# The output projection's weights in sixteen loads spread over attention, in place of one

**Trace summary.** One profiled execution on the slowest core, in us unless ns is written; L12 is line 12 of the kernel. 1 busy time (PEld: TensorE's weight loads), 2 busy tenths in 40 slices (PEclk: granted clock), 3 DMA queues, 4 the chain that ended last, 5 costly groups with the idle time before them and its releaser, 6 DMA issues. The chain is left out here.

```text
span 2038.3 us, 55132 instructions
## 1 busy us (share of the span) xinstructions
PE 1935.4 (95%) x21382; PEld 1184.9 (58%) x21382; DVE 1234.5 (61%) x3284; ACT 932.2 (46%) x1969; POOL 1421.2 (70%) x1627
## 2 busy tenths in 40 slices
PE   4799989999999999999999999999969998999998
PEld 3466656666666666666666666666634443444443
DVE  6587558757866875886687588668625552121221
ACT  4355645555655555565555556555632211121110
POOL 1599979989999998999899899999930001131221
PEclk8799999999999999999999999999989999999999
DMA  6233263223224322322522332242246620000000
GB/s 205 58 66 46 46 158 65 46 50 76 44 53 87 61 46 55 71 46 51 98 51 46 59 66 46 51 81 52 38 155 227 217 83 1 16 5 21 5 16 21
DMA packets 301572, 136.79 MB, mean 67 GB/s; under 512 B 248336, under 2 KB 285456, under 8 KB 299792
## 3 DMA queue, kind: packets, MB, share of 16 engines
q1 hardware_dynamic: 301328, 133.43, 28.5%
HBM read 49.48 MB, written 25.17 MB: 37 GB/s over the span
## 5 line engine op out<-in xcount | busy, mean ns | idle before, releaser
L789 POOL TENSOR_TENSOR pl<-p 128x512 f16<-128x512 f32 (+3 forms) x1280 | 1136.3, 919 | 108.2 <-ACT p L637 107.0
L637 ACT ACTIVATE p<-a_ps 128x512 f32<-128x512 f32 (+3 forms) x1280 | 674.3, 532 | 606.1 <-PE a_ps L570 384.4
L704 DVE TENSOR_REDUCE mpart<-a_ps 128x1 f32<-128x512 f32 x768 | 514.2, 685 | 117.6 <-PE a_ps L554 114.7
L586 PE MATMUL a_ps<-v,p 128*128 128x65 f16 x4352 | 527.7, 193 | 14.9 <-POOL pl L789 11.3
L588 PE MATMUL a_ps<-v,p 128*128 128x64 f16 x4352 | 530.1, 194 | 0.0
L590 PE MATMUL a_ps<-v,pl 128*128 128x65 f16 x4352 | 526.9, 192 | 0.0
L586 PEld LDWEIGHTS a_ps<-v,p 128*128 128x128 bf16 x4352 | 412.1, 97 | 121.6 <-issue 16.8
L588 PEld LDWEIGHTS a_ps<-v,p 128*128 128x128 bf16 x4352 | 405.8, 97 | 103.2 <-issue 0.2
L554 PE MATMUL a_ps<-k_hl,q_hh 128*128 128x512 f16 (+3 forms) x1280 | 441.3, 350 | 24.6 <-issue 12.4
L569 PE MATMUL a_ps<-q_hh,k_hl 128*128 128x512 f16 (+3 forms) x1280 | 444.4, 347 | 2.5
L570 PE MATMUL a_ps<-q_lm,k_h 128*128 128x512 f16 (+3 forms) x1280 | 444.8, 347 | 0.0
(11 more groups left out here) (96 smaller groups left out, 2268.2 us busy)
## 6 DMA issues: line engine op xcount, KB each, us to landing
attn_scratch<-o_turn SPq DMA_DIRECT2D x64, 256.0 KB, 2.8
p_att<-attn_scratch SPq DMA_DIRECT2D x32, 512.0 KB, 4.3
raw<-ffn_t SPq DMA_DIRECT2D x12, 1024.0 KB, 5.0
wraw<-w_in_t SPq DMA_DIRECT2D x8, 768.0 KB, 5.0
resid_scratch<-raw SPq DMA_DIRECT2D x4, 1024.0 KB, 4.3
raw<-w_out_t SPq DMA_DIRECT2D x1, 4096.0 KB, 16.8
x<-resid_scratch SPq DMA_DIRECT2D x4, 1024.0 KB, 7.5
out<-x SPq DMA_DIRECT2D x16, 256.0 KB, 2.1
```

What stands on the lines that cost most here:

```text
L586: nc.tensor.matmul(o, weights, v[:, par, j, 0:VU], start=(j == 0 and t == 0), stop=False, skip_group_check=True)
L637: nc.scalar.activation(p32[:, i % RING, r * P:CHUNK], sbank(i)[:, r * P:CHUNK], ACT.Exp, scale=SCALE).then_inc(exp_done, 1)
L704: nc.vector.reduce_max(mpart[:, u % 2, t, kk:kk + 1], bank, AX.X).then_inc(maxs_used, 1)
L789: nc.gpsimd.tensor_tensor(pl[:, i % RING, cols], p32[:, i % RING, cols], p_high[:, i % RING, cols], ALU.subtract).then_inc(low_ready, 1)
```

**Timings so far.**

| what | value |
| --- | --- |
| time, median of 3 | 2042.52 us (2041.71 to 2043.63) |
| the profiled execution's time | 2040.19 us |
| its span in the profile | 2038.3 us |
| TensorE busy | 1935.4 us (95%) |
| GpSimd busy | 1421.2 us (70%) |
| VectorE busy | 1234.5 us (61%) |
| ScalarE busy | 932.2 us (46%) |
| load of the output weights | 1 of 4096 KB, 16.8 us from issue to landing |
| stores of attention's output | 64 of 256 KB, 2.8 us each (median) |
| transposes of `q_hh`, of `q_lm` | 128 each, 2.5 and 2.4 us (median) |

**Task.**

```python
y = x * jax.lax.rsqrt(jnp.mean(x * x, axis=-1, keepdims=True) + RMS_EPS) * rms_w
y = jnp.einsum('bsm,cm->bsc', y, w_in)
...
q = _rope(q)
k = _rope(k)
qk = jnp.einsum('bghsd,bgxpd->bghsp', q, k) * DQK ** (-0.5)
qk = jnp.where(causal, qk, -jnp.inf)
attn = jax.nn.softmax(qk, axis=-1)
o = jnp.einsum('bghsp,bgxpd->bghsd', attn, v)
o = o.transpose(0, 3, 1, 2, 4).reshape(b, s, NUM_HEADS * DV)
y = jnp.einsum('bsc,mc->bsm', o, w_out)
return x + y
```

**Patch.** The one load at the top of group 1 (the second of 0 to 7) is taken out. In groups 1 to 4, each of the four stores of a group is followed by the load of one sixteenth: 128 rows of the weights, 256 KB, into the same place of `raw` as before. The wait for the residual's store stays at the top of group 1, and the wait at the end counts sixteen loads.

```diff
+            def load_w_out(k):
+
+                sp.dma_start(raw[:, k * D:(k + 1) * D], w_out_t[k * P:(k + 1) * P, :]).then_inc(w_out_in, 16)
+
...
                 if g == 1:
                     sp.wait_ge(z_out, 16 * NCH)
-                    sp.dma_start(raw.rearrange("p (k n) -> p k n", n=D), w_out_t.rearrange("(k p) n -> p k n", p=P))\
-                        .then_inc(w_out_in, 16)
                 sp.wait_ge(exp_done, g * STEPS + EXP_AHEAD)
                 for kind, c, *arg in TRANSFERS:
                     if final and arg[1] == 1:
                         continue
                     {"turn": turn_out, "store": store, "hh": query_high, "lm": query_low, "k": keys}[kind](g, c, *arg)
+                    if kind == "store" and 1 <= g <= CT // NCH:
+                        load_w_out((g - 1) * NCH + c)
             turn_out(GROUPS, NCH - 1, 0, -1)
             store(GROUPS, NCH - 1, 0, -1)
             sp.wait_ge(w_loaded, 16 * GROUPS)
-            sp.wait_ge(w_out_in, 16)
+            sp.wait_ge(w_out_in, 16 * CT)
```

**Outcome.** About level: a run takes 0.44% less time than it did.

| | before | after |
| --- | --- | --- |
| time, median of 5 | 2041.71 us (2038.93 to 2043.63) | 2032.45 us (2031.1 to 2034.41) |
| span of the profiled execution | 2038.3 us | 2031.6 us |
| second group of attention | 185.95 us | 177.39 us |
| from the top of the second group to the first load of the output projection | 1249.19 us | 1240.62 us |

The ratio is 0.9956, 95% interval 0.9942 to 0.9971: faster, by 9.3 us between the medians (6 to 12 us by the interval). The forecast was 2034.2 us. The stretch in the last row is read from one profiled execution of each kernel: it shortened by 8.57 us.

What follows compares the result with a forecast made beforehand. TensorE was taken to set the pace in attention. From 2042.5 us the forecast took off 8.65 us for the second group's extra time and added 0.3 us for the small loads: 2034.2 us, between 2031.5 and 2037.5.

Steps and rivals of the forecast that it cites:

- Main cause: Top of attention's second group: the 4096 KB load is off the path; what queued behind it costs 8.65 us.
- The size: Second group of attention: removing the block gains 8.65 us by the difference of two groups, 9.6 us at most.
- the other figure: Second group: TensorE's wait and lower clock together, 7.5 + 2.1 = 9.6 us, the most the change could gain.
- The clock term: Second group, after TensorE's pause: clock 0.82 and 0.84 for 20 us; full clock would need 2.1 us less.
- The cost of the small loads: Sixteen 256 KB loads in attention: 0.3 us in all, for one or two transposes a little late.
- The rival that a small load would hold each transpose behind it by more than its slack: Sixteen times in attention: 0.7 us of TensorE time each, 11 us back with lower clock, 2045 us; chance of slower 0.02.
- The mechanism: SyncE's queue, second group: the load held a query-row transpose 9.67 us, delaying the next transpose; TensorE stood 7.5 us.

**Why the prediction was right.**

**Main cause, right.** The prediction held that the large load itself is not on the path, and that the extra time of the second group comes from what it makes late. One load of 4096 KB stood, at the top of the second group, ahead of a transpose of queries that TensorE needed about 11 us later. The transpose was issued 10.95 us into the group and landed 18.4 us into it, and TensorE stood 7.5 us. With the load left out altogether the group took 178.03 us in place of 185.95, and with the change 177.39. With the same sixteen small loads issued at the old place the kernel took 2039.47 us, against 2040.26 before; with the single large load moved to a quiet stretch of 15 us in the same group it took 2031.82 us. So the gain comes from moving the bytes away from an urgent transpose, and not from cutting them.

**The size, right.** The prediction had two figures for it, and preferred the lower: it read the gain from the difference of two neighbouring groups with the same work, 185.95 less 177.30, which is 8.65 us, and took 0.3 us off for the small loads. Measured from the top of the second group to the first load of the output projection, the change took out 1249.19 - 1240.62 = 8.57 us. The medians differ by 9.3 us, with an interval of 6 to 12 us that holds the 8.35 us forecast. What the medians have beyond 8.57 is within their spread: beside other executions of the kernel before (median 2040.26) the kernel with no load was 7.3 us faster and the one with the load in the quiet stretch 8.4. The medians could not have told 8.65 from the other figure, 9.6 us; only the traces, one execution of each kernel, favour the lower. The time came out about 1.8 us under the forecast of 2034.2 us, of which 0.8 us is that the forecast started from a median of before of 2042.5, where all five executions gave 2041.71.

**The clock term, too large.** The other figure added 2.1 us for the lower clock to the wait of 7.5 us: it took the mean clock of two windows of 10 us, 0.82 and 0.84, called both "after the pause", and charged the mean to all the work in them. But the pause, from about 267.8 to 275.3 us, lies inside the first of them. Finer windows of the kernel before show where the clock, the third column from the right, was low:

```profile
265.00:267.80 2.80, 2.77 (x43) 1.89 (x40) 2.72 (x8) 1.43 (x4) 1.77 (x3) 1.00 1.02 358
...
270.00:272.00 2.00, 0.00 (x0) 0.00 (x0) 0.00 (x0) 0.00 (x0) 0.00 (x0) 0.85 1.07 382
272.00:274.00 2.00, 0.00 (x0) 0.00 (x0) 0.00 (x0) 0.00 (x0) 0.00 (x0) 0.50 1.80 71
...
275.30:276.30 1.00, 1.00 (x6) 0.60 (x7) 0.37 (x1) 0.00 (x0) 0.00 (x0) 0.50 1.25 241
276.30:277.30 1.00, 1.00 (x5) 0.48 (x4) 0.32 (x1) 0.00 (x0) 0.00 (x0) 0.50 1.00 189
277.30:278.30 1.00, 1.00 (x5) 0.46 (x3) 0.00 (x0) 0.00 (x0) 0.00 (x0) 0.53 0.91 168
278.30:279.30 1.00, 1.00 (x7) 0.59 (x6) 0.12 (x1) 0.00 (x0) 0.00 (x0) 1.00 0.00 0
```

The 2.77 us of work in the first of these windows ran at full speed, before the pause. Half speed fell partly into the pause, where it costs nothing, and then on 3.0 us of work, which costs 1.5 us. Wait and clock make 9.0 us, against 8.57 taken out; the remaining 0.4 us may have been absorbed elsewhere, and no run separates it from the spread of the groups. The Trainium skill, in "TensorE: Matmul & The Clock Gate", section "Part 1: The HAM clock gate (the "warmup" mystery)", has a table of two states of the clock, 1.2 GHz and 2.4 GHz. These rows agree, with 1.00 or 0.50 in every window that does not span a switch.

**The cost of the small loads, small as forecast.** The prediction charged 0.3 us for one or two query transposes that come late behind them. In the four groups that carry them there are three such waits, 1.4 us together and 0.8 the longest. But over the kernel with no load at all the change has only 0.26 us in the whole stretch. Groups differ among themselves by up to 1.4 us, so that 0.26 is so near to 0.3 is chance; the traces show only that the cost is small. The prediction put the time that a small load holds the transfer engines at 1.05 us, its share of the large one's 16.8 us by bytes. Each small load took 3.5 us (median) from issue to landing, and no run shows how much of that holds up others. The rival that a small load would hold each transpose behind it by more than its slack, 11 us in all, did not come about: the change took 2032.45 us, not the 2045 us that this would give.

**The mechanism was told too narrowly.** The prediction blamed only what queued behind the load in SyncE's queue: a transpose whose issue was held for 9.67 us and the one after it. With the same load issued by ScalarE on its own queue, ahead of the transposes, SyncE issued at once, and still the transpose landed 13.8 us after issue, TensorE waited 4.8 us and the kernel took 2037.06 us, against 2039.99 before. Most of the lateness arises behind the queues, in what they share; taking the load out of SyncE's queue is worth 2.6 us of it. The Trainium skill states, in "DMA: Bandwidth & Descriptors", section "Issuing engines are not separate DMA queues", that transfers run on the same 16 DMA engines and interleave there, whichever engine started them. This run is in line with that: 13.8 us to land beside a block on another queue, where the median is 2.5. That the wait is in the engines, and not in the memory behind them, was not tested apart. The forecast did not depend on this, as the change takes the block away from the queue and from what stands behind it.

**What to carry to other kernels.**

A bulk load that nothing waits for is not free where it is issued: look at which small transfer comes next, in any queue, when its reader needs it, and put the load where the gap is longer than its landing (14.7 us for 4096 KB into a gap of 15 us cost nothing here). Cutting it up gained nothing here until the pieces were also spread, and another engine's queue was a partial remedy. Where the kernel repeats itself, compare the group with the suspect against its neighbour: that difference, 8.65 us, lay nearer to the 8.57 us that the traces show than the 9.6 us from the wait and the mean clock. A mean clock over a window that spans a pause does not tell at which clock the work in it ran.

**What the runs showed of the hardware that was not expected.**

- After the 4096 KB load, the next issue on SyncE's queue took 9.67 us, a usual one 1.2 us; after 2048 KB it took 2.47 us. Sixteen issues of 256 KB back to back took 7.98 us together, 0.5 us each where one by itself takes 0.55, so they kept the transposes waiting nearly as long.
- With half of the load at the old place TensorE waited only 2.3 us, and still the clock fell, once TensorE had been at work again for about 1 us: 0.50 from 270 to 273 us. So a wait of 2.3 us cost another 1.7 us (half of some 3.4 us), as much as the wait of 7.5 us did (1.5 us). Of these 4.0 us the second group shows 2.7 (180.70 less 178.03, the group with no load).
- Halving the load at the old place took 5.1 us off the landing of the transpose behind it (18.4 to 13.4 us into the group), and TensorE's wait went from 7.5 to 2.3 us, by nearly the same 5.2 us. TensorE came to the transpose about 11 us into the group in both, so what is saved in landing is saved in waiting.
